# High halves of expert weights written to memory during attention, and expert weights loaded through ScalarE's queue

**Profiler page.** One profiled execution on the slowest core, in us unless ns is written; L12 is line 12 of the kernel. 1 busy time (PEld: TensorE's weight loads), 2 busy tenths in 40 slices (PEclk: granted clock), 3 DMA queues, 4 the chain that ended last, 5 costly groups with the idle time before them and its releaser, 6 DMA issues.

```text
span 994.1 us, 16116 instructions
## 1 busy us (share of the span) xinstructions
PE 657.2 (66%) x5084; PEld 591.5 (60%) x5084; DVE 534.8 (54%) x1859; ACT 343.1 (35%) x1116; POOL 338.5 (34%) x376
## 2 busy tenths in 40 slices
PE   1710000043787878877876299797898797999995
PEld 1510000021576666666664299797898797999994
DVE  4328886784668777777675244243343243444442
ACT  1310000001566666665774033232332232333331
POOL 3000000002552232232122383875867776232132
PEclk9965555565689998999999599898998899999997
DMA  8062111003430000000001375776665782112121
GB/s 239 21 106 32 35 23 17 13 0 127 134 121 13 33 23 11 33 23 12 34 28 38 111 231 136 214 221 175 183 173 143 217 233 43 21 32 32 22 35 18
DMA packets 83436, 83.41 MB, mean 84 GB/s; under 512 B 42825, under 2 KB 71473, under 8 KB 83249
## 3 DMA queue, kind: packets, MB, share of 16 engines
q0 software_dynamic: 26592, 59.84, 22.6%
q1 hardware_dynamic: 52288, 21.29, 9.0%
q10 hardware_dynamic: 4496, 1.57, 0.6%
HBM read 64.51 MB, written 18.12 MB: 83 GB/s over the span
## 4 chain that ended last, share of the span: by engine, by line
PE 32%; DVE 27%; POOL 13%; DMA 10%; issue 9%; ACT 6%; SPq 2%; POOLq 1%; ACTq 0%; DVEq 0%
PE bank L1006 10%; POOL wsplit L551 8%; PE bank L1021 6%; DMA wsplit<-in_W 5%; DVE align L1083 4%; PE bank L945 3%; PE bank L961 2%; DVE attention L1304 2%; DVE align L1081 2%; DVE mn L1080 2%; PE bank L866 2%; PE bank L900 2%; DVE nm L1298 1%; DMA out<-X,ids 1%; ACT attention L734 1%
## 5 line engine op out<-in xcount | busy, mean ns | idle before, releaser
L1006 PE MATMUL bank<-KZ,wsplit 128*128 128x256 f32 x1920 | 255.8, 287 | 13.2 <-POOL wsplit L551 11.7
L1006 PEld LDWEIGHTS bank<-KZ,wsplit 128*128 128x128 f32 x1920 | 244.0, 194 | 14.0 <-issue 14.0
L1360 DVE SCALAR_TENSOR_TENSOR bank<-bank,b2T,X 128x256 f32<-128x256 f32 x160 | 78.8, 493 | 216.0 <-ACT X L778 216.0
L778 ACT ACTIVATE X<-bank,b1T 128x256 f32<-128x256 f32 x160 | 75.8, 474 | 254.5 <-PE bank L1006 254.5
L1021 PE MATMUL bank<-wsplit,QT 128*128 128x256 f32 x960 | 144.9, 292 | 7.0 <-DVE QT L1351 4.7
L1021 PEld LDWEIGHTS bank<-wsplit,QT 128*128 128x128 f32 x960 | 127.9, 195 | 14.7 <-DVE QT L1351 8.0
L551 POOL TENSOR_TENSOR wsplit<-raw,wsplit 128x1024 fp32r<-128x1024 f32 x48 | 113.5, 2388 | 35.6 <-DMA wsplit<-in_W 34.5
L945 PE MATMUL bank<-ident,attention 128*128 128x128 f32 x384 | 70.0, 294 | 49.3 <-DVE attention L1304 29.1
L819 PE MATMUL bank<-CE,rowin 8*120 8x15 f32 x2 | 0.6, 365 | 147.5 <-DVE align L1117 147.5
L536 POOL DMA_DIRECT2D raw<-in_W x24 | 19.1, 795 | 222.9 <-DVE X L1142 216.3
L819 PEld LDWEIGHTS bank<-CE,rowin 8*120 8x120 f32 x2 | 0.5, 295 | 147.9 <-DVE align L1117 147.9
(11 more groups left out here) (223 smaller groups left out, 1156.4 us busy)
## 6 DMA issues: line engine op xcount, KB each, us to landing
raw<-in_W POOLq DMA_DIRECT2D x24, 1024.0 KB, 5.6
wsplit<-in_W POOLq DMA_DIRECT2D x24, 1024.0 KB, 9.2
X<-expert_rows SPq DMA_DIRECT2D x21, 256.0 KB, 2.7
expert_rows<-padrow SPq DMA_DIRECT2D x8, 260.0 KB, 3.3
X<-in_x SPq DMA_DIRECT2D x8, 256.0 KB, 5.1
dist_skewed<-align SPq DMA_DIRECT2D x4, 512.0 KB
align<-dist_skewed SPq DMA_DIRECT2D x4, 512.0 KB, 6.8
out<-X SPq DMA_DIRECT2D x8, 256.0 KB, 2.1
```

The lines of the kernel that those rows point to most:

```text
L778: act.activation(silu[:, f % 2, :], HB[f % 3][:, 0, :], ACT.Silu, bias=b1T[:, e, f:f + 1]).then_inc(s_silu, 1)
L1006: last = pe.matmul(HB[f % 3][:, j, :], w[:, c, o], x[:, c, :], start=(c == 0 and k == 0), stop=(c == 1 and k == 2))
L1360: dve.scalar_tensor_tensor(HB[f % 3][:, 0, :], HB[f % 3][:, 1, :], b2T[:, e, f:f + 1], silu[:, f % 2, :], ALU.add, ALU.mult).then_inc(s_hb, 1)
```

**Timings so far.**

- median time: 988.88 us (986.73 to 992.73)
- profiled execution, its own time: 995.84 us
- its span, mean granted TensorE clock: 994.1 us, 0.851
- TensorE matmuls busy over the span: 657.2 us (66%)
- GpSimd, ScalarE busy over the span: 338.5 us (34%), 343.1 us (35%)
- one undisturbed iteration of the expert stage on TensorE (chain, 850.98 to 869.47 us): 18.5 us
- first matmul of the experts, last transfer: 569.6 us, about 990 us
- issue of one 1,024 KB load on ScalarE's queue (b3b): 0.408 us, 4.6 us to landing
- issue of one 1,024 KB raw load on GpSimd's queue: 0.8 us
- best slices of the transfer engines in the expert stage: about 400 GB/s
- share of the transfer engines in 235 to 440 and 440 to 520 us: 0.16, 0.07

**Computes.**

```python
def moe(x, router_w, router_b, W1, b1, W2, b2, W3, b3):
    logits = x @ router_w + router_b
    topv, topi = jax.lax.top_k(logits, TOP_K)            # TOP_K = 2
    topw = jax.nn.softmax(topv, axis=-1)
    onehot = jax.nn.one_hot(topi, N_EXPERTS, dtype=x.dtype)
    comb = jnp.einsum('bsk,bske->bse', topw, onehot)
    h1 = jnp.einsum('bsd,edf->ebsf', x, W1) + b1[:, None, None, :]   # 8 experts, 256 x 1024
    h2 = jnp.einsum('bsd,edf->ebsf', x, W2) + b2[:, None, None, :]
    h = h2 * jax.nn.silu(h1)
    eo = jnp.einsum('ebsf,efd->ebsd', h, W3) + b3[:, None, None, :]  # 1024 x 256
    return jnp.einsum('bse,ebsd->bsd', comb, eo)
```

**Modification.** Three things change. From the second batch of attention on, GpSimd issues one casting transfer for each matrix of one further expert, from memory to memory, into a new tensor `whi`. In the expert stage ScalarE's queue loads the raw matrix and the finished high half of all three matrices of the next expert, six transfers at once, as soon as TensorE has finished the last but one expert and GpSimd has made all earlier low halves; the third raw buffer lies in the part of X that is free by then. GpSimd keeps the subtractions alone, and its iteration has another order: it computes the weights before it waits for the last add, and lets go of the metadata after it has the result of TensorE in hand. The first expert (`fetch0`, `high0`, `convert0`) is loaded as before.

```diff
--- before.py
+++ after.py
@@ -52,6 +52,7 @@
         dsk = nc.dram_tensor("dist_skewed", [SLOTS, P, CW], fp32, kind=kind).ap()
         rcost = nc.dram_tensor("cum_cost", [B, RROWS, S], fp32, kind=kind).ap()
 
+        whi = nc.dram_tensor("high_weights", [NE, 3, P, (4 * F + FC * D) // 3], f32r, kind=kind).ap()
         xs_rows = nc.dram_tensor("expert_rows", [NE * CAP, RW], fp32, kind=kind).ap()
 
 
@@ -223,9 +224,10 @@
         free = X[:, :, :].rearrange("p t d -> p (t d)")
         XS = free[:, 0:2 * D].rearrange("p (u w) -> p u w", u=2)
         xsH, xsL = KZ[:, 0, 0:2, :], KZ[:, 0, 2:4, :]
-        silu = X[:, 4:6, :]
-        Yt = X[:, 8:10, :]
-        Yb = X[:, 10:12, :]
+        silu = X[:, 2:4, :]
+        Yt = X[:, 4:6, :]
+        Yb = X[:, 6:8, :]
+        raws = [raw[:, 0, :], raw[:, 1, :], X[:, 8:16, :].rearrange("p t d -> p (t d)")]
         hH, hL = QT[:, 0], QT[:, 1]
         MT = sb("MT", [P, 2, META])
         wrow = sb("wrow", [P, 2])
@@ -326,6 +328,9 @@
         s_hb = sem("s_hb")
         s_it = sem("s_it")
         s_raw = [sem("s_raw0"), sem("s_raw1")]
+        s_rawe = [sem("s_rawe0"), sem("s_rawe1"), sem("s_rawe2")]
+        s_hi0 = sem("s_hi0")
+        s_wc = [sem(f"s_wc{e}") for e in range(NE)]
         s_cv = sem("s_cv")
         s_hiw = [sem("s_hiw0"), sem("s_hiw1"), sem("s_hiw2")]
         s_hi = sem("s_hi")
@@ -529,42 +534,64 @@
                         pool.indirect_dma_start(xs_rows, bass.IndirectOffsetOnAxis(pos[:, q, u, k:k + 1], 0),
                                                 ROW[:, q, u, :], None).then_inc(s_sct[q], 16)
 
-            def fetch(n):
-
-                w = A[("W1", "W2", "W3")[n % 3]][n // 3].rearrange("(c p) n -> p c n", p=P)
-                c = 2 if n % 3 < 2 else FC
-                pool.dma_start(raw[:, n % 2, :].rearrange("p (c n) -> p c n", c=c), w).then_inc(s_raw[n % 2], 16)
+            def matrix(e, k):
+                return A[("W1", "W2", "W3")[k]][e].rearrange("(c p) n -> p c n", p=P), (2, 2, FC)[k]
+
+            def third(t, k):
+                return t[:, k * (WN // 3):(k + 1) * (WN // 3)]
+
+            def fetch0(k):
+
+                w, c = matrix(0, k)
+                pool.dma_start(raw[:, k % 2, :].rearrange("p (c n) -> p c n", c=c), w).then_inc(s_raw[k % 2], 16)
+
+            def high0():
+                for k in range(3):
+                    w, c = matrix(0, k)
+                    pool.dma_start(third(wsplit[0][:, 0, :], k).rearrange("p (c n) -> p c n", c=c), w).then_inc(s_hi0, 16)
+
+            def high_rows(e):
+
+                for k in range(3):
+                    w, c = matrix(e, k)
+                    pool.dma_start(whi[e, k].rearrange("p (c n) -> p c n", c=c), w).then_inc(s_wc[e], 16)
+
+            def split(e, k, src):
+                hi, lo = third(wsplit[e % 2][:, 0, :], k), third(wsplit[e % 2][:, 1, :], k)
+                for j in range(2):
+                    c = slice(j * CP, (j + 1) * CP)
+                    pool.tensor_tensor(lo[:, c], src[:, c], hi[:, c].bitcast(fp32), ALU.subtract).then_inc(s_cv, 1)
+
+            def convert0():
+                pool.wait_ge(s_hi0, 48)
+                for k in range(3):
+                    pool.wait_ge(s_raw[k % 2], 16 * (k // 2 + 1))
+                    split(0, k, raws[k % 2])
+                    if k == 0:
+                        pool.wait_ge(s_cv, 2)
+                        fetch0(2)
 
             def convert(e):
-                for n in range(3 * e, 3 * e + 3):
-                    k, c = n % 3, 2 if n % 3 < 2 else FC
-                    o = slice(k * (WN // 3), (k + 1) * (WN // 3))
-                    w = A[("W1", "W2", "W3")[k]][e].rearrange("(c p) n -> p c n", p=P)
-                    pool.dma_start(wsplit[e % 2][:, 0, o].rearrange("p (c n) -> p c n", c=c), w).then_inc(s_hiw[k], 16)
-                for n in range(3 * e, 3 * e + 3):
-                    o = slice(n % 3 * (WN // 3), (n % 3 + 1) * (WN // 3))
-                    hi, lo = wsplit[e % 2][:, 0, o], wsplit[e % 2][:, 1, o]
-                    pool.wait_ge(s_raw[n % 2], 16 * (n // 2 + 1))
-                    pool.wait_ge(s_hiw[n % 3], 16 * (e + 1))
-                    for k in range(2):
-                        c = slice(k * CP, (k + 1) * CP)
-                        pool.tensor_tensor(lo[:, c], raw[:, n % 2, c], hi[:, c].bitcast(fp32), ALU.subtract).then_inc(s_cv, 1)
-                    if n + 2 < 3 * NE:
-                        pool.wait_ge(s_cv, 2 * n + 2)
-                        fetch(n + 2)
+                for k in range(3):
+                    pool.wait_ge(s_rawe[k], 16 * e)
+                    pool.wait_ge(s_hiw[k], 16 * e)
+                    split(e, k, raws[k])
 
             pool.wait_ge(s_w, 16 * NW)
             pool.wait_ge(s_x1, 2 * B)
             pool.wait_ge(s_bT, 1)
-            fetch(0)
-            fetch(1)
+            fetch0(0)
+            fetch0(1)
+            high0()
             pool.memset(V[:, :, :, :], 0.0).then_inc(s_vz, 1)
             rope(0)
             for b in range(B + 1):
                 if b + 1 < B:
                     rope(b + 1)
                 if b == 0:
-                    convert(0)
+                    convert0()
+                elif b < NE:
+                    high_rows(b)
                 if b >= 2:
                     rows_out(b - 2)
                 if b >= 1:
@@ -583,30 +610,28 @@
             cum = [0]
             for e in range(NE):
                 if e + 1 < NE:
-                    if e:
-                        pool.wait_ge(s_it, cum[e])
-                        pool.sem_inc(s_padrow, 1)
                     convert(e + 1)
                 cum.append(pool.value_load(regs[0:1, NE + e:NE + e + 1], min_val=e + 1, max_val=8 * (e + 1)))
                 with pool.Fori(cum[e], cum[e + 1]) as i:
                     pool.wait_ge(s_mt, 16 * i + 16)
+                    pool.sem_inc(s_padrow, 1)
+                    pool.tensor_scalar(wrow[:, :], MT[:, :, 1], float(e), None, ALU.is_equal).then_inc(s_wr, 1)
+                    pool.wait_ge(s_wr, i * 4 + 1)
+                    pool.sem_inc(s_padrow, 1)
+                    pool.tensor_tensor(wrow[:, :], wrow[:, :], MT[:, :, 2], ALU.mult).then_inc(s_wr, 1)
+                    pool.wait_ge(s_wr, i * 4 + 2)
+                    pool.sem_inc(s_padrow, 1)
+                    pool.tensor_tensor(wrow[:, :], wrow[:, :], MT[:, :, 3], ALU.add).then_inc(s_wr, 1)
+                    pool.wait_ge(s_wr, i * 4 + 3)
+                    pool.wait_ge(s_yt, i + 1)
                     pool.wait_ge(s_add, 32 * i + 32)
                     pool.sem_inc(s_padrow, 1)
-                    pool.tensor_copy(ids[:, :], MT[:, :, 0])
-                    pool.tensor_scalar(wrow[:, :], MT[:, :, 1], float(e), None, ALU.is_equal).then_inc(s_wr, 1)
-                    pool.wait_ge(s_wr, i * 3 + 1)
-                    pool.sem_inc(s_padrow, 1)
-                    pool.tensor_tensor(wrow[:, :], wrow[:, :], MT[:, :, 2], ALU.mult).then_inc(s_wr, 1)
-                    pool.wait_ge(s_wr, i * 3 + 2)
-                    pool.sem_inc(s_padrow, 1)
-                    pool.tensor_tensor(wrow[:, :], wrow[:, :], MT[:, :, 3], ALU.add).then_inc(s_wr, 1)
-                    pool.wait_ge(s_wr, i * 3 + 3)
-                    pool.sem_inc(s_mtf, 1)
-                    pool.wait_ge(s_yt, i + 1)
-                    pool.sem_inc(s_padrow, 1)
+                    pool.tensor_copy(ids[:, :], MT[:, :, 0]).then_inc(s_wr, 1)
                     for u in range(2):
                         last = pool.tensor_scalar(Yb[:, u, :], Yt[:, u, :], wrow[:, u:u + 1], 1.0, ALU.mult, ALU.mult)
                     last.then_inc(s_y, 1)
+                    pool.wait_ge(s_wr, i * 4 + 4)
+                    pool.sem_inc(s_mtf, 1)
                     pool.wait_ge(s_y, i + 2)
                     pool.sem_inc(s_padrow, 1)
                     for u in range(2):
@@ -763,6 +788,22 @@
             act.wait_ge(s_bTs, 1)
             act.wait_ge(s_regs, 1)
             cum = [0] + [act.value_load(regs[0:1, NE + e:NE + e + 1], min_val=e + 1, max_val=8 * (e + 1)) for e in range(NE)]
+
+            def fetch(e):
+
+                act.wait_ge(s_wc[e], 48)
+                act.wait_ge(s_cv, 6 * e)
+                for k in range(3):
+                    o = slice(k * (WN // 3), (k + 1) * (WN // 3))
+                    w, c = A[("W1", "W2", "W3")[k]][e].rearrange("(c p) n -> p c n", p=P), (2, 2, FC)[k]
+                    act.dma_start(raws[k].rearrange("p (c n) -> p c n", c=c), w).then_inc(s_rawe[k], 16)
+                    act.dma_start(wsplit[e % 2][:, 0, o].bitcast(fp32), whi[e, k].bitcast(fp32)).then_inc(s_hiw[k], 16)
+
+            act.wait_ge(s_bout, 16 * (B + 1))
+            act.wait_ge(s_base, B)
+            for q in range(2):
+                act.wait_ge(s_sct[q], 64 * B // 2)
+            fetch(1)
             act.wait_ge(s_xsp, 1)
             act.activation(xsH, XB[:, :, :], ACT.Copy).then_inc(s_xh, 1)
 
@@ -771,6 +812,9 @@
```

(3 more changed lines are left out.)

**Estimate beforehand.** GpSimd's round for a two-iteration expert falls from 41.5 to about 31 us, under TensorE's 37.0. Removed 38 us, given back 17 (11, 4 and 2), net 21: 968 us, range 952 to 982.

**Outcome.** The edit cost 2.8% of the run time.

The changed kernel takes 1,019.58 us, the median of 4 runs (1,013.86 to 1,022.34), against 989.39 us for the kernel before beside it: a ratio of 1.028 (95% interval 1.025 to 1.031). It is slower; 968 us was forecast.

The account below looks back on a forecast made before the run.

Parts of the forecast that it names:

- The step that failed: Expert stage, ScalarE: six issues of 0.4 us ahead of the first silu of six experts give back 4 us.
- The slower way that the forecast named: Expert stage: ScalarE's issues block behind 6 MB, 10 us for seven experts, about 1023 us; slower by over 1% 0.06.
- The waits that go away: Expert stage, TensorE: 30.0 us of waits for token rows and split weights removed, with the clock 38 us.
- No cost of the copies in attention: Attention: copies add 6 MB of traffic a batch and 3 us of GpSimd's free time, costing nothing.
- The experts with one iteration: Expert stage: ScalarE stands for the last low half in two such experts, some 5.5 us each, 11 us.
- The first row load: Start of the expert stage: this load shares the rings with 6 MB, giving back 2 us.
- 38 - 15 = 23: Expert stage: 38 us removed, less 11 for experts with a single iteration and 4 for ScalarE's issues.

**Why the prediction was wrong.**

**The main cause.** In the changed kernel ScalarE issues the six loads of the next expert and then computes silu for the present one, in one instruction stream. The sixth issue took 7.7 us where one alone takes 0.4, held up by the number of pieces in the five transfers before it: 1,792 contiguous runs, 1,024 of them the raw W3 in runs of 1 KB. For six of seven experts it took 6.2 to 8.4 us. The first of the six runs before TensorE has work. Behind the other five silu starts late, TensorE fills its three banks and idles 7.5 to 9.3 us, and an iteration of 18.5 us becomes one of 28.3 to 29.4 us: 52.3 us together. Two runs show it. With the last of the six loads issued by GpSimd, bytes unchanged, the stage fell from 429.5 to 396.5 us and the kernel took 0.998 of the time before. With all six left on ScalarE and only the raw W3 read as 8 KB runs, 896 pieces fewer for each expert and as many bytes, no issue was longer than 1.0 us, the stage lasted 396.6 us and the kernel took 984.9 us in one run (its experts' results are other numbers). The transfers were as fast with the short pieces: the last low half of an expert was begun 19.9 to 21.7 us after the first issue, and 19.7 to 21.3 us with the long ones. Fewer pieces are also longer ones here, and what it is in the queue that holds the sixth issue, the runs do not show.

**The step that failed.** The forecast priced the issues at 0.4 us each and entered 4 us for six of them ahead of the first silu of six experts; six times 2.4 would be 14.4, and no reason is given for 4. That 0.4 us was measured on one transfer of 1,024 KB into an empty queue. Back to back the six took 10.5 us (616.68 to 627.19), and the stalled iterations lost 52.3 us. The net price is less, 429.5 - 396.5 = 33 us, as other waits come out once these are gone. Where no issue was long, the burst cost little: with W3 in long runs the first iterations of two experts took 19.7 and 19.9 us in place of 18.5.

**The slower way that the forecast named.** It said that ScalarE's issues might block while 6 MB are ahead of them, 10 us for each of seven experts, which gave about 1,023 us, and gave a slower kernel a chance of 0.06. That is what happened, and 9.8 to 10.9 us an iteration is its price; but it was five iterations and not seven, 52.3 us and not 70. That 1,023 comes so near the measured 1,019.6 is partly luck, as the number had nothing for three other losses: 3.5 us in the one expert whose issue did not block, 4.7 more at the first row load, and 2.9 at the end. By the spans: 994.1 before, less 38.8 for waits gone, plus 52.3, 3.5, 6.7 and 2.9, makes the 1,020.6 measured to 0.1. Nor did the bytes ahead block the issue, but the pieces.

The Trainium skill, Perfetto Trace Analysis, section "DMA Instruction — HWDGE (DVE, Sync)", says that the recorded time of such an issue runs from its semaphores being satisfied until the sequencer is free again, with the wait for the descriptor generator and the making of the descriptors in it, and that a transfer engine may begin before they are all made, "particularly if more descriptors are generated than fit in the descriptor buffer". The trace agrees that the issuing engine stands for that time: silu started 0.3 us behind the issue of 7.7 us. With W3 in long runs the same transfer of 1,024 KB was recorded with 0.5 us; which part of the issue had grown, no run here shows.

**The waits that go away: right.** The forecast said that the 18.3 us of waits for rows and the 11.7 us for split weights lead back to GpSimd's round and would go once the casting loads leave it. They went: between 600 and 850 us 1.3 us for rows and nothing for split weights remained. With all six loads moved back to GpSimd both returned (18.1 and 14.2 us). Where the long issue is gone as well, with the sixth load issued by GpSimd, a little of them shows again, 5.5 and 1.9 us. The forecast's sum for this step has a slip: 30.0 us of waits, 2.7 us of slow clock twice and 1.4 us four times make 41 us and not 38, and the second of the two slow groups of 36 matmuls took 6.44 us, so 2.0 and not 2.7. The trace of the changed kernel bears out a number near it: what the stage of 20 iterations lost on 20 times 18.5 us was 42.5 us before, and 3.7 us after the change, without the six iterations in which TensorE waited over 2 us for the hidden activations: 38.8 less. What these long iterations may have hidden is not in it.

**No cost of the copies in attention: right.** The forecast put the weight copies that GpSimd issues during attention at nothing. The first row load was issued at 564.40 us with them and 564.12 us without.

**The experts with one iteration: right in kind, mis-sized.** The forecast gave 5.5 us to each of two, for ScalarE standing until the last low half is made. In the changed kernel the long issue hides this. With five issues on ScalarE it appears as iterations of 25.9 and 25.7 us, 7.4 and 7.2 above 18.5, the slow clock behind the wait included.

**The first row load: mis-sized.** The forecast gave it 2 us for sharing the transfer engines with the first 6 MB. It cost 6.7 us: 256 KB beside six loads of 1,024 KB took 9.2 us from issue to landing instead of 2.8. With five of these loads moved behind ScalarE's first copy of the rows, the sixth on GpSimd, it took 3.0 us where it had taken 12.0, and the kernel gained 4.9 us. The Trainium skill, DMA: Bandwidth & Descriptors, section "Queues, rings and completion order", says that a transfer engine takes turns between queues packet by packet. The trace agrees as far as it goes: only two of ScalarE's six loads were issued before the small one on SyncE's queue, 2.1 MB or some 5 us at the 400 GB/s of the profile, so with the 2.8 us that it takes alone some 8 us (an estimate). It took 9.2 us, and 12.0 us with the sixth load on GpSimd's queue, so it gave way to later ones as well. No run here shows the single turns.

**The end: missed and open.** From the last matmul to the end it takes 14.9 us, 12.0 before. In all three other runs in which ScalarE issues expert loads it took 14.9 to 15.4 us, and 11.9 us with all loads on GpSimd. The surplus lies behind the last instruction of GpSimd, 8.3 us in the changed kernel and 5.8 before, and for the most part behind the last transfer too, which had ended by about 1,014 us of 1,020.6 and 990 us of 994.1. No engine has an instruction there, and the cause stays open.

**Where the forecast gain went.** Without the long issue the stage is 412.5 - 396.5 = 16 us shorter than before, where the forecast had 38 - 15 = 23. Of these 16, 8.4 are lost at the start in that run (first matmul at 578.0 in place of 569.6 us) and 3.3 at the end; that leaves 4 us by the spans (989.8 and 994.1), and by the times a ratio of 0.998. Behind them the long issue adds 33 us, and the changed kernel is slower.

Still open is why one of the seven sixth issues, in the changed kernel that of 697.34 us, took only 0.67 us with the same pieces ahead of it. It started 3.5 us after the first of its six, the others 2.6 to 2.9 us; whether these 0.6 us made the room is not shown.

**What to carry to other kernels.**

An engine that both computes on the critical path and issues transfers pays for its issues, and a price measured on one transfer does not hold for a burst: count the pieces (runs that are contiguous on both sides), not the bytes and not the instructions. Read the issue rows of the queue by maximum and not by median; here the median was 0.67 us and the maximum 8.4. Fewer and longer pieces, or an engine for the last transfers that nothing waits for, cost no bandwidth and took the long issue away; some waits of 5 to 6 us stayed, for low halves that ScalarE had to await before it could issue.

Loads that are wanted much later should start behind the small one that is wanted now, even on another queue. The later start has a cost to set against it: here the stage began 7.0 us earlier and lasted 4.4 us longer.

**What the hardware showed that was not expected.**

An issue on ScalarE's hardware queue can hold ScalarE. With 1,792 pieces the five issues of a burst went through in 2.6 to 2.9 us; a sixth transfer, of 128 pieces, then held ScalarE for 6.2 to 8.4 us in six bursts of seven (in the seventh, 3.5 us after the first issue, for 0.67 us). With 896 of the pieces in front gone, all 42 issues took at most 1.0 us. GpSimd issued the same 1,920 pieces with starts 0.5 to 0.9 us apart.

Idle time costs TensorE more than its length. In the changed kernel around the stall of 620 to 629 us (columns: window, its length, busy us of TensorE, of its weight load, DVE, ScalarE and GpSimd with counts, granted clock, share of the transfer engines, GB/s):

```profile
620.00:624.00 4.00, 1.23 (x11) 1.03 (x9) 0.00 (x0) 0.00 (x0) 2.95 (x2) 1.00 1.02 416
624.00:628.00 4.00, 0.00 (x0) 0.00 (x0) 0.03 (x1) 0.54 (x2) 3.55 (x2) 0.68 1.10 363
628.00:632.00 4.00, 2.53 (x12) 2.54 (x13) 2.03 (x5) 1.32 (x4) 1.57 (x2) 0.50 1.05 360
632.00:636.00 4.00, 4.00 (x21) 4.00 (x21) 0.81 (x2) 0.75 (x2) 4.00 (x2) 0.54 1.08 404
```

The granted clock falls to 0.50, the 1.2 GHz level, in the idle time and stays there for about 6 us after TensorE has work again at 629.5 (in slices of 1 us it is 0.50 up to 635 us, 0.66 in the next and 1.00 from 636 us on). So a stall of 8.2 us costs 10.9.
